# Cross attention with a second, transposed set of scores in place of transposed probabilities

## The chip, the cores and the metric

The kernel runs on the 8 cores of one Trainium2 chip. Each core takes 2 of the 16 sequences of the batch and does all six layers for them; the cores exchange nothing. The metric is the device time of the slowest core, in microseconds (us), lower is better. Matrix work is in float32, apart from the last layer, which is in bf16.

## The reference

A decoder of two blocks with normalisation behind each layer. x is 16 x 128 x 256, the context 16 x 128 x 128, with a two-dimensional position for each token. The layers are: self attention (16 heads of 16, causal), cross attention (32 heads of 8), a feed-forward layer with routed low-rank experts; then latent attention (16 heads), cross attention again (32 heads of 8, other weights), a ternary feed-forward layer. The change touches the two cross attention layers. For one sequence each computes

```python
q  = rope(x @ Wq, pos)                    # 128 x 32 heads x 8
k, v = split(ctx @ Wkv)                   # k = rope(k, pos)
s  = einsum('qhd,khd->hqk', q, k) / sqrt(8)
p  = softmax(s, axis=-1)                  # exp(s - rowmax) / rowsum
o  = einsum('hqk,khd->qhd', p, v)         # 128 x 256
x  = layernorm(x + o @ Wout + bout)
```

## The kernel before

**Layout.** T = 128 tokens of a sequence lie on the 128 partitions. The 32 heads of a cross layer are worked in 8 groups of HG = 4. All eight PSUM banks are given out by hand: s_bank (banks 0, 1) for scores, pT_bank (2, 3) for transposed probabilities, pv_bank (4, 5) for the outputs, front (6) for projections and their transposes, back (7) for the output projection.

**One group of a cross layer.** S (line 555): one matmul of a 64-row tile, queries as the stationary operand, against 512 columns of kdiag, in which the keys of four heads stand side by side, each masked to its own rows (GpSimd makes them, line 1359, four per sequence). Groups g and g+1 sit on rows 0 to 63 and 64 to 127. A float32 matmul is two instructions in the trace, so S of two groups shows as x4. R (line 1058): VectorE takes the row maxima. M (line 1066): VectorE subtracts them into SBUF. X (line 841): ScalarE takes the exponential. PT (line 564): TensorE transposes the four 128x128 tiles, ScalarE copies them back in two pieces (line 850). PV (line 588): four matmuls, each with 32 columns of v_cross (eight of v and a one, which gives the row sum) as the stationary operand, each to its own 32 PSUM partitions; ScalarE copies the result (line 858). PO (line 595) transposes it, and VectorE divides by the row sum (lines 1101, 1103). After the last group oT (line 611) transposes the 256 outputs, ScalarE copies them, and y (line 633) multiplies with Wout; VectorE adds the residual (z, line 1115), takes statistics (lines 1119 to 1126), GpSimd raises the variance to the power -1/2 (line 1374), and VectorE writes the normalised x (xn, line 1130).

**Before a group can run.** kx (line 484) projects the keys, VectorE rotates them (lines 1010, 1016), GpSimd adds the two halves (line 1345), kT (line 490) transposes them, ScalarE copies, GpSimd expands them to kdiag. v (line 454), xT, q (line 467), qT (line 474) follow in the same way; all of them share the bank front, one after the other.

**Order.** Each engine runs its instructions in order. The order is written by hand in SCHEDULE, one line for each pair of layer and sequence; a name is a step, its digit the group, "<" and ">" say that the step belongs to the sequence before or after. walk() goes through this one list for each engine and emits the instructions that the step has there. So a wait of one step holds up all that stands behind it on the same engine. GpSimd's steps go through the same list: kdiag, the rstd, the residual. Weight products of the latent layer (prep0 to prep5, lines 646 and 651) are put into the first cross layer, the rounding of the last layer's weights (ternary, lines 1083 to 1087) into the latent and second cross layer. All DMAs go through SP's queue, in the order in which they are written.

## Time and profile before

| | |
|---|---|
| median of 3 runs | 260.51 us (259.2 to 261.03) |
| the profiled execution | 257.71 us |
| its span on the slowest core (core 6) | 255.6 us |
| spans of the eight cores | 251.2 to 255.6 us |
| busy, TensorE | 215.6 us (84%) |
| busy, VectorE | 174.2 us (68%) |
| busy, ScalarE | 120.5 us (47%) |
| busy, GpSimd | 68.4 us (27%) |
| DMA, of 16 engines | 22% |

In the rows PE is TensorE (PEld its weight loads), DVE is VectorE, ACT is ScalarE, POOL is GpSimd, SP the queue that issues DMAs. Busy PE holds the latency of a matmul too, so the time from one start to the next says more than the sum. The span runs from the first to the last instruction of a core; 2.1 us of the execution lie outside it.

### The profile page before, as it was taken

What the parts mean: (1) busy time and instruction counts of PE and PEld (TensorE: products, weight loads), DVE (VectorE), ACT (ScalarE), POOL (GpSimd) and SP (SyncE); (2) the same over time, 40 slices, a digit from 0 to 9 for tenths busy, and PEclk for the clock granted to TensorE, in tenths of its full rate; (3) what the DMA queues carried; (4) which work ended last, traced back from release to release, by engine and by line L of the source; (5) the groups of instructions that cost most, each with busy time, mean ns of one, the idle gap of its engine ahead of it and who ended that gap; (6) DMA issues with size and microseconds to landing.
All of it is one profiled execution on the core that took longest, in us unless ns stands there. A gap on an engine that the chain in (4) does not pass through costs nothing.

```text
span 255.6 us, 4323 instructions; the slowest of 8 cores (251.2 to 255.6 us)
## 1 busy us (share of the span) xinstructions
PE 215.6 (84%) x1448; PEld 145.3 (57%) x1448; DVE 174.2 (68%) x450; ACT 120.5 (47%) x289; POOL 68.4 (27%) x91
## 2 busy tenths in 40 slices
PE   8489997898999899888898899989898899683662
PEld 8134454465645458767786789878574355351131
DVE  0296465685668862684488665797898857769983
ACT  2045444347665574676323253334345465644450
POOL 3044017216201000501473033465317300012111
PEclk9999997999999999999999999999999979979555
DMA  5689999200040019300000000000005000000001
GB/s 97 185 188 320 329 277 319 95 0 0 3 164 0 4 67 268 162 0 3 0 1 4 0 0 3 0 3 0 0 0 190 0 0 3 0 0 3 1 0 41
DMA packets 9365, 17.43 MB, mean 68 GB/s; under 512 B 4256, under 2 KB 6560, under 8 KB 8320
## 3 DMA queue, kind: packets, MB, share of 16 engines
q1 hardware_dynamic: 9344, 17.16, 22.4%
q8 instruction: 12, 0.20, 0.3%
q14 instruction: 9, 0.07, 0.1%
HBM read 16.89 MB, written 0.26 MB: 67 GB/s over the span
## 4 chain that ended last, share of the span: by engine, by line
PE 53%; DVE 23%; issue 9%; ACT 6%; POOL 5%; DMA 3%; SPq 0%; POOLq 0%; DVEq 0%; ACTq 0%
PE bank L555 10%; PE bank L564 7%; PE bank L588 6%; DVE row_max L1058 3%; PE bank L728 3%; PE bank L520 3%; PE bank L524 3%; DVE shifted L1066 3%; DMA w_self<-in_self_qkv 3%; PE bank L633 2%; PE bank L693 2%; POOL kdiag L1359 2%; PE bank L463 2%; DVE xs L1130 2%; PE bank L583 2%
## 5 line engine op out<-in xcount | busy, mean ns | idle before, releaser
L1058 DVE TENSOR_REDUCE row_max<-bank 128x4 f32<-128x512 f32 x48 | 32.8, 684 | 12.0 <-PE bank L555 10.6
L841 ACT ACTIVATE probs<-shifted 128x512 f32<-128x512 f32 x48 | 30.3, 632 | 20.1 <-DVE shifted L1066 19.4
L1066 DVE TENSOR_TENSOR shifted<-bank,row_max 128x512 f32<-128x512 f32 x48 | 33.2, 691 | 4.2
L850 ACT COPY probsT<-bank 128x256 f32<-128x256 f32 x96 | 30.7, 370 | 5.4 <-PE bank L564 5.0
L564 PE MATMUL bank<-ident,probs 128*128 128x128 f32 x192 | 32.5, 294 | 0.0
L555 PE MATMUL bank<-kdiag,qkT 64*128 64x512 f32 x80 | 30.8, 640 | 0.8 <-DVE shifted L1066 0.6
L1374 POOL TENSOR_TENSOR rs<-var,minus_half 128x1 f32<-128x1 f32 x12 | 6.6, 548 | 88.5 <-DVE var L1126 88.5
L564 PEld LDWEIGHTS bank<-ident,probs 128*128 128x128 f32 x192 | 22.1, 148 | 9.1 <-issue 7.1
L858 ACT COPY ov_sb<-bank 128x128 f32<-128x128 f32 x40 | 10.6, 265 | 25.3 <-PE bank L588 24.6
L588 PE MATMUL bank<-probsT,v_cross 128*32 128x128 f32 x256 | 17.0, 300 | 5.9 <-ACT probsT L850 5.1
L1359 POOL TENSOR_TENSOR kdiag<-qkT,cross_mask 128x512 f32<-128x512 f32 x16 | 17.2, 1106 | 3.2 <-ACT qkT L809 3.2
L1101 DVE RECIPROCAL rec<-bank 128x4 f32<-128x4 f32 x48 | 8.5, 176 | 13.7 <-PE bank L595 12.6
L588 PEld LDWEIGHTS bank<-probsT,v_cross 128*32 128x32 f32 x256 | 7.6, 112 | 13.1 <-issue 7.0
L1391 POOL TENSOR_TENSOR kdiag<-kdiag 128x512 f32<-128x512 f32 x8 | 10.6, 1324 | 14.4 <-DVE kdiag L1053 7.3
L555 PEld LDWEIGHTS bank<-kdiag,qkT 64*128 64x128 f32 x80 | 8.6, 184 | 8.1 <-issue 4.6
L1103 DVE TENSOR_TENSOR o_sb<-bank,rec 128x32 f32<-128x32 f32 (+2 forms) x48 | 11.3, 235 | 1.7
L595 PE MATMUL bank<-ident,ov_sb 128*128 128x128 f32 x40 | 12.2, 305 | 0.0
L1345 POOL TENSOR_TENSOR qk<-rot_a,rot_b 128x256 f32<-128x256 f32 x4 | 3.8, 952 | 25.3 <-DVE rot_b L1016 25.3
L595 PEld LDWEIGHTS bank<-ident,ov_sb 128*128 128x128 f32 x40 | 5.9, 148 | 7.6 <-issue 6.1
L1130 DVE TENSOR_SCALAR xs<-z,mv,rs 128x256 f32<-128x256 f32 x12 | 7.0, 586 | 4.6 <-POOL rs L1374 4.6
L520 PE MATMUL bank<-qcT,w_cat 128*128 128x128 f32 x64 | 8.8, 281 | 1.4 <-issue 0.9
L693 PE MATMUL bank<-xT,w_lora_w 128*128 128x128 f32 x64 | 9.8, 275 | 0.0
(206 smaller groups left out, 427.0 us busy)
## 6 DMA issues: line engine op xcount, KB each, us to landing
raw<-in_lat_o SPq DMA_DIRECT2D x1, 2048.0 KB, 19.1
w_lora_w<-in_lora_w SPq DMA_DIRECT2D x1, 1280.0 KB, 21.2
raw<-in_lat_kv SPq DMA_DIRECT2D x1, 1024.0 KB, 9.6
w_lora_w<-in_lat_q SPq DMA_DIRECT2D x1, 1024.0 KB, 12.4
w_lora_w<-in_lora_w SPq DMA_DIRECT2D x1, 1024.0 KB, 5.8
raw<-in_bit_gate SPq DMA_DIRECT2D x1, 1024.0 KB, 6.9
raw<-in_bit_val SPq DMA_DIRECT2D x1, 1024.0 KB, 12.3
raw<-in_bit_out SPq DMA_DIRECT2D x1, 1024.0 KB, 14.3
```

Source lines behind the costliest of these rows:

```text
L520: mm = pe.matmul(front[:, j * T:(j + 1) * T], w_cat[:, HG * g + j, 0:128], qcT[:, s, :], start=True, stop=True)
L555: mm = pe.matmul(sbank[:, :], qkT[rows, s, g * 2 // ph.groups, :], keys.rearrange("p h t -> p (h t)"), start=not ph.causal, stop=True)
L564: mm = pe.transpose(pT_bank[j // 2][:, j % 2 * T:(j % 2 + 1) * T], probs[:, g % 2, j, :], ident[:, :])
L588: mm = pe.matmul(pv_bank[g % 2][OVW * j:OVW * (j + 1), 0:T], v[:, s, h * step:h * step + OVW], probsT[:, g % 2, j, :], start=True, stop=True)
L595: pe.transpose(pv_bank[g % 2][:, T:2 * T], ov_sb[:, g % 2, :], ident[:, :]).then_inc(sem["po_ps"], 1)
L693: pe.matmul(bank[q][:, f * T:(f + 1) * T], w["lora_w1"][:, c, cols], xT[:, s, c, :], start=(f == 0 and c == 0), stop=False, skip_group_che ...
L841: nc.scalar.activation(probs[:, g % 2, :, :], shifted[:, g % 2, :, :], ACT.Exp, scale=float(ph.scale)).then_inc(sem["p_exp"], 1)
L850: nc.scalar.copy(probsT[:, g % 2, 2 * j:2 * j + 2, :].rearrange("p h t -> p (h t)"), pT_bank[j][:, 0:2 * T]).then_inc(sem["pT_sb"], 1)
L1058: V.tensor_reduce(row_max[:, g % 2, :], s_bank[g % 2][:, :].rearrange("p (h t) -> p h t", h=HG), AX_X, ALU.max).then_inc(sem["row_max"], 1)
L1066: V.tensor_tensor(shifted[:, g % 2, :, :], s_bank[g % 2][:, :].rearrange("p (h t) -> p h t", h=HG), bc(row_max[:, g % 2, :], 2, T), ALU.su ...
L1130: V.tensor_scalar(xs[:, (ph.index + 1) % 2, s, :], z[:, s, :], mv[:, s, 0:1], rs[:, s, :], ALU.subtract, ALU.mult).then_inc(sem["xn_ready" ...
L1359: P.tensor_tensor(kdiag[:, s, HG * g:HG * (g + 1), :], bc(qkT[:, s, 2 + chunk, :], 1, HG), bc(mask, 2, T), ALU.mult).then_inc(sem["k_diag" ...
```

## The change

For the cross layers alone, the probabilities are no longer computed with the query on the partition and then transposed. Instead:

- S is computed as before, but only for the row maxima: four matmuls of 32 rows at a time (a quad of four groups, one bank each, banks 0 to 3), two quads per sequence. R writes minus the maximum into gaps that are left between the values of q (qx: value, gap, value, gap, ...); the gaps of the keys (kx) are filled with ones.
- kE transposes the keys with their gaps (four transposes, one copy), E0 and E1 transpose the queries with their gaps (two transposes and a copy each), and GpSimd expands the latter into four tiles qdiag.
- C multiplies keys by expanded queries, with the gap rows in the contraction: the result is the score with the key on the partition, the row maximum already subtracted. Two groups per step, in 64-row tiles, to banks 0 and 1 or 2 and 3. X takes the exponential straight from PSUM into probsT. M, PT and their copies are gone.
- PV writes each group to its own 8 of 32 rows by a zero-padded v (v_pad) and accumulates four groups in one bank; a second set of four matmuls with padded ones gives the row sums beside it. N (two per sequence) takes the reciprocal over 128x128 and the product, and its result is already oT. PO, oT and their copies are gone for the cross layers.
- The weights of the second cross layer share the tiles of the first, and are loaded once the first no longer needs them.
- SCHEDULE is rewritten; the keys of the second sequence are prepared (kx, kT) one unit earlier.

```diff
 SCHEDULE (the lines of the first cross layer; ">>" is two units on)
+    "X1 PT0 <PO3 S2 S3 <oT0 R2 >kx M2 PV0 <y <stats X2 <var <xn PT1 >kT R3 M3 >kE >v >xT PO0 PV1 X3 PT2 >q PO1 PV2 "
+    "PT3 PO2 PV3 >qT >S0 PO3 >R0 >R1 oT0 >R2 >R3 y >S1 >E0 stats >R4 var >R5 xn >>kx >R6 >R7 >>kT",
+
+    "C0 X0 E1 X1 C1 PV0 PV1 X2 X3 >kE >v C2 >xT PV2 PV3 X4 X5 C3 N0 >q PV4 PV5 X6 X7 prep0 >qT PV6 PV7 N1 >S0 prep1 "
+    ">R0 >R1 y stats >R2 var >R3 xn >S1 >E0 >R4 >R5 >R6 >R7 prep2",
+
+    "C0 X0 E1 X1 C1 PV0 PV1 X2 X3 >xT C2 PV2 PV3 >ru0 X4 X5 >ru1 C3 N0 PV4 PV5 >ru2 X6 X7 prep3 PV6 >ru3 PV7 >ru4 "
+    "prep4 N1 >zT prep5 >spread",
 SCHEDULE (the lines of the second cross layer)
+    "X1 >kx PT0 <oT1 <ternary2 ternary3 S2 R2 M2 ternary4 >kT <y <stats <var PV0 <xn >kE >v X2 PT1 S3 R3 M3 >xT "
+    "PV1 X3 PT2 >q PV2 PT3 >qT PV3 >S0 oT0 >R0 >R1 oT1 >R2 >R3 y >S1 >E0 stats >R4 var >R5 xn >>kx >R6 >R7 "
+    ">ternary5 >>kT",
+
+    "C0 X0 E1 X1 C1 PV0 PV1 X2 X3 >kE >v ternary6 C2 >xT PV2 PV3 X4 X5 C3 N0 >q PV4 PV5 X6 X7 >qT ternary7 PV6 PV7 "
+    "N1 >S0 >R0 >R1 y stats >R2 var >R3 xn >S1 >E0 >R4 >R5 >R6 >R7",
+
+    "C0 X0 E1 X1 C1 PV0 PV1 X2 X3 >quant0 C2 PV2 PV3 X4 X5 >quant1 C3 N0 PV4 PV5 X6 X7 ternary8 >quant2 >quant3 PV6 "
+    "PV7 N1 >xqT",
@@ SP
-            load_weights(4)
...
+            sp.wait_ge(sem["y_ps"], cross0.at("y_ps", NB - 1))
+            sp.wait_ge(sem["xb_ready"], cross0.at("xb_ready", NB - 1))
+            load_weights(4)
+
+            sp.wait_ge(sem["y_ps"], latent.at("y_ps", NB - 1))
@@ TensorE
-                        pe.wait_ge(sem["kT_sb"], ph.at("kT_sb", s))
+                        pe.wait_ge(sem["kE_sb"], ph.at("kE_sb", s))
...
+                def kE_step(s, ph=ph):
+                    pe.wait_ge(sem["kT_sb"], ph.at("kT_sb", s))
+                    pe.wait_ge(sem["gaps"], ph.at("gaps", s))
+                    for c in range(4):
+                        mm = pe.transpose(front[:, c * T:(c + 1) * T],
+                                          kx[s][:, 64 * c:64 * c + 64, :].rearrange("p x e -> p (x e)"), ident[:, :])
+                    mm.then_inc(sem["kE_ps"], 1)
+                def S_quad(s, i, ph=ph):
+                    before = (ph, s - 1) if s else (phases[ph.index - 1], NB - 1)
+                    if i:
+                        pe.wait_ge(sem["row_max"], ph.at("row_max", s, QG - 1))
+                    elif before[0].kind == "cross":
+                        pe.wait_ge(sem["p_exp"], before[0].at("p_exp", before[1]))
...
+                    for r in range(QG):
+                        rows = slice(32 * r, 32 * r + 32)
+                        keys = kdc[s][rows, HG * i:HG * i + HG, :]
+                        mm = pe.matmul(bank[r][:, :], qkT[rows, s, i, :], keys.rearrange("p h t -> p (h t)"),
+                                       start=True, stop=True)
+                def C_step(s, p, ph=ph):
+                    pe.wait_ge(sem["q_diag"], ph.at("q_diag", s, p))
+                    if p == 0:
+                        pe.wait_ge(sem["kE_sb"], ph.at("kE_sb", s))
+                    if p < 2:
+                        pe.wait_ge(sem["row_max"], ph.at("row_max", s, QG + 2 * p + 1))
+                    else:
+                        pe.wait_ge(sem["p_exp"], ph.at("p_exp", s, 2 * p - 3))
+                    for h in range(2):
+                        rows = slice(64 * h, 64 * h + 64)
+                        mm = pe.matmul(bank[2 * (p % 2) + h][:, :], kTx[s][rows, p, :],
+                                       qdiag[s][rows, p, :, :].rearrange("p j t -> p (j t)"), start=True, stop=True)
+                def PV_cross(s, g, ph=ph):
...
+                    for j in range(HG):
+                        c0 = PAD + 32 * (16 * i + 4 * j + r) - 8 * r
+                        pe.matmul(o_bank[32 * j:32 * j + 32, 0:T], v_pad[:, s, c0:c0 + 32], probsT[:, g % 2, j, :],
+                                  start=(r == 0), stop=(r == QG - 1), skip_group_check=True)
+                    for j in range(HG):
+                        mm = pe.matmul(o_bank[32 * j:32 * j + 32, T:2 * T], ones_pad[:, PAD - 8 * r:PAD - 8 * r + 32],
+                                       probsT[:, g % 2, j, :], start=False, stop=(r == QG - 1),
+                                       skip_group_check=True)
@@ y, cross layers
+                            pe.wait_ge(sem["o_T"], ph.at("o_T", s))
+                            pe.wait_ge(sem["z_ready"], ph.at("z_ready", s, -1))
+                            if ph.index == 1:
+                                pe.wait_ge(prep_sb, Y_PREPS[s])
@@ ScalarE
+                def X_cross(s, g, ph=ph):
+                    act.wait_ge(sem["st_ps"], ph.at("st_ps", s, g // 2))
+                    act.wait_ge(sem["pv_ps"], ph.at("pv_ps", s, g - 2))
+                    nc.scalar.activation(probsT[:, g % 2, :, :].rearrange("p j t -> p (j t)"), bank[g % 4][:, :],
+                                         ACT.Exp, scale=float(ph.scale)).then_inc(sem["p_exp"], 1)
@@ VectorE
+                    V.tensor_reduce(qx[s][:, 32 * g:32 * g + HG, 1], bank[g % QG][:, :].rearrange("p (h t) -> p h t", h=HG),
+                                    AX_X, ALU.max, negate=True).then_inc(sem["row_max"], 1)
+                def N_step(s, i, ph=ph):
+                    dve.wait_ge(sem["pv_ps"], ph.at("pv_ps", s, QG * i + QG - 1))
+                    V.reciprocal(den_rec[:, :], pv_bank[i][:, T:2 * T]).then_inc(sem["den_rec"], 1)
+                    dve.wait_ge(sem["den_rec"], ph.at("den_rec", s, i))
+                    V.tensor_tensor(oT[:, s, i, :], pv_bank[i][:, 0:T], den_rec[:, :], ALU.mult).then_inc(sem["o_T"], 1)
@@ GpSimd
-            P.memset(v_cross[:, :, :], 1.0).then_inc(filled, 1)
+            P.memset(v_pad[:, :, :], 0.0).then_inc(filled, 1)
...
+                    pool.wait_ge(sem["kx_ps"], ph.at("kx_ps", s))
+                    P.memset(kx[s][:, :, 1], 1.0).then_inc(sem["gaps"], 1)
+                    P.memset(qx[s][:, :, 1], 0.0).then_inc(sem["gaps"], 1)
                     pool.wait_ge(sem["kx_read"], ph.at("kx_read", s))
...
+                def E_step(s, i, ph=ph):
+                    pool.wait_ge(sem["mT_sb"], ph.at("mT_sb", s, i))
+                    for p in (2 * i, 2 * i + 1):
+                        P.tensor_tensor(qdiag[s][:, p, :, :], bc(qTx[s][:, p, :], 1, HG),
+                                        bc(cross_mask[:, HG:2 * HG], 2, T), ALU.mult).then_inc(sem["q_diag"], 1)
```

## Rows read from the trace of the kernel before

**Rows 1.** The page, chain that ended last: shares of the span by engine.
```profile
PE 53%; DVE 23%; issue 9%; ACT 6%; POOL 5%; DMA 3%; SPq 0%; POOLq 0%; DVEq 0%; ACTq 0%
```
**Rows 2.** Busy time by stretch; each stretch starts at a first row maximum.
```profile
48.90:97.10 48.20, 44.13 (x343) 26.21 (x343) 34.84 (x106) 29.25 (x81) 7.88 (x10) 1.00 0.12 40
183.20:229.10 45.90, 40.12 (x282) 23.13 (x282) 35.32 (x92) 25.64 (x72) 8.91 (x10) 0.93 0.08 27
```
Columns: length; busy PE, PEld, DVE, ACT, POOL, with instructions; granted clock of TensorE; DMA share, GB/s.

**Rows 3.** Timeline of the first cross layer: start, us, engine, line, operation, count.
```profile
57.33 0.59 PE L588 MATMUL bank<-probsT,v_cross 128*32 128x128 f32 x8 [0.45 <-DVE o_sb L1103]
57.85 0.66 PE L564 MATMUL bank<-ident,probs 128*128 128x128 f32 x4
58.44 1.13 PE L555 MATMUL bank<-kdiag,qkT 64*128 64x512 f32 x4
59.50 0.48 PE L454 MATMUL bank<-w_cross_kv,ctxT 128*128 128x256 f32 x1
...
63.37 1.03 PE L467 MATMUL bank<-w_cross_q,xT 128*128 128x256 f32 x4
...
65.34 0.73 POOL L1340 TENSOR_TENSOR qk<-rot_a,rot_b 128x256 f32<-128x256 f32 x1 [3.50 <-DVE rot_b L1016]
```
**Rows 4.** Chain that ended last, second cross layer: two row maxima, one loop apart.
```profile
216.16 0.68 DVE row_max L1058
...
220.98 0.68 DVE row_max L1058
```
**Rows 5.** Timeline of VectorE: first row maximum of each layer's second sequence.
```profile
71.35 0.68 DVE L1058 TENSOR_REDUCE row_max<-bank 128x4 f32<-128x512 f32 x1
...
203.45 0.68 DVE L1058 TENSOR_REDUCE row_max<-bank 128x4 f32<-128x512 f32 x1
```
**Rows 6.** Groups by line and form: count, busy us, mean ns, idle before and releaser.
```profile
L1066 DVE TENSOR_TENSOR shifted<-bank,row_max 128x512 f32<-128x512 f32 x48 | 33.2, 691 | 4.2
L1058 DVE TENSOR_REDUCE row_max<-bank 128x4 f32<-128x512 f32 x48 | 32.8, 684 | 12.0 <-PE bank L555 10.6 <-PE bank L550 1.3
L564 PE MATMUL bank<-ident,probs 128*128 128x128 f32 x192 | 32.5, 294 | 0.0
L555 PE MATMUL bank<-kdiag,qkT 64*128 64x512 f32 x80 | 30.8, 640 | 0.8 <-DVE shifted L1066 0.6 <-issue 0.2
L850 ACT COPY probsT<-bank 128x256 f32<-128x256 f32 x96 | 30.7, 370 | 5.4 <-PE bank L564 5.0
L841 ACT ACTIVATE probs<-shifted 128x512 f32<-128x512 f32 x48 | 30.3, 632 | 20.1 <-DVE shifted L1066 19.4
L1359 POOL TENSOR_TENSOR kdiag<-qkT,cross_mask 128x512 f32<-128x512 f32 x16 | 17.2, 1106 | 3.2 <-ACT qkT L809 3.2
L1101 DVE RECIPROCAL rec<-bank 128x4 f32<-128x4 f32 x48 | 8.5, 176 | 13.7 <-PE bank L595 12.6 <-PE bank L583 0.9
L1374 POOL TENSOR_TENSOR rs<-var,minus_half 128x1 f32<-128x1 f32 x12 | 6.6, 548 | 88.5 <-DVE var L1126 88.5
...
L1010 DVE TENSOR_TENSOR rot_a<-bank,cos_x 128x256 f32<-128x256 f32 x8 | 3.4, 421 | 5.4 <-PE bank L467 3.9 <-PE bank L484 1.5
```
**Rows 7.** Timeline and groups: y of the latent layer, prep0, and prep2 to prep5.
```profile
188.19 3.62 PE L633 MATMUL bank<-w_vo,oT 128*128 128x256 f32 x16
...
53.60 2.00 PE L646 MATMUL bank<-raw,w_lora_w 128*128 128x64 f32 x16
...
L651 PE MATMUL bank<-raw 128*64 128x256 f32 x32 | 4.3, 392 | 0.0
```
**Rows 8.** Busy time by stretch and timeline, around a fall of the granted clock.
```profile
201.55:204.96 3.41, 2.76 (x12) 0.82 (x14) 2.44 (x6) 1.40 (x4) 0.02 (x1) 0.99 0.00 0
204.97:208.38 3.41, 3.40 (x25) 2.22 (x26) 2.36 (x7) 2.18 (x6) 0.00 (x0) 0.51 0.00 0
...
205.49 1.12 PE L564 MATMUL bank<-ident,probs 128*128 128x128 f32 x4
206.82 0.88 PE L588 MATMUL bank<-probsT,v_cross 128*32 128x128 f32 x8
```

More of the change, by code:

```diff
@@ L37 @@
 HG = 4
+QG = 4
+PAD = 24
 PVW = 96
@@ L473, in qkT_step @@
                     for c in range(4 if ph.kind == "self" else 2):
-                        mm = pe.transpose(front[:, c * T:(c + 1) * T], qk[:, s, c, :], ident[:, :])
+                        rows = qk[:, s, c, :] if ph.kind == "self" else qx[s][:, c * 128:(c + 1) * 128, 0]
+                        mm = pe.transpose(front[:, c * T:(c + 1) * T], rows, ident[:, :])
                     mm.then_inc(sem["qkT_ps"], 1)
@@ new lines, in E_step @@
+                def E_step(s, i, ph=ph):
+                    pe.wait_ge(sem["qk_sb"], ph.at("qk_sb", s))
+                    pe.wait_ge(sem["gaps"], ph.at("gaps", s))
+                    pe.wait_ge(sem["row_max"], ph.at("row_max", s, QG * i + QG - 1))
+                    before = (ph, s - 1) if s else (phases[ph.index - 1], NB - 1)
+                    name = "o_T" if before[0].kind == "cross" else "o_norm"
+                    pe.wait_ge(sem[name], before[0].at(name, before[1]))
+                    for c in range(2):
+                        mm = pe.transpose(pv_bank[i][:, (2 + c) * T:(3 + c) * T],
+                                          qx[s][:, 128 * i + 64 * c:128 * i + 64 * c + 64, :].rearrange("p x e -> p (x e)"),
+                                          ident[:, :])
+                    mm.then_inc(sem["mT_ps"], 1)
@@ L927, in _ @@
                     "xT": xT_step, "sines": sines, "v": v_step, "qkT": qkT_step, "qT": qkT_step,
-                    "kT": kT_step, "down": down, "cT": cT, "Q": Q, "X": X, "PT": PT,
+                    "kT": kT_step, "down": down, "cT": cT, "Q": Q, "X": X_cross if ph.kind == "cross" else X, "PT": PT,
+                    "kE": kE_step, "E": E_step,
                     "PV": PV, "oT": oT_step, "prep": prep, "ru": ru, "zT": zT_step, "spread": spread_step,
@@ L1293, in _ @@
                     "angles": angle_step, "sines": sines, "v": v_step, "qk": first(qk_step), "q": first(qk_step),
-                    "kx": kx_step, "down": first(down), "norm": norm, "Q": Q, "R": row_maximum, "M": shift, "y": y_step,
+                    "kx": kx_step, "down": first(down), "norm": norm, "Q": Q,
+                    "R": row_max_cross if ph.kind == "cross" else row_maximum, "N": N_step, "M": shift, "y": y_step,
                     "stats": stats_step, "var": var_step, "xn": xn_step,
@@ L1355, in kT_step @@
                     pool.wait_ge(sem[name], ph.at(name, s))
-                    for g in range(ph.groups // 2):
-                        chunk = g * 4 // ph.groups
-                        mask = self_mask[:, :] if ph.kind == "self" else cross_mask[:, g % 2 * HG:(g % 2 + 1) * HG]
+                    for g in range(2):
+                        chunk = g
+                        mask = self_mask[:, :] if ph.kind == "self" else cross_mask[:, 0:HG]
                         P.tensor_tensor(kdiag[:, s, HG * g:HG * (g + 1), :], bc(qkT[:, s, 2 + chunk, :], 1, HG),
@@ L1412, in _ @@
                     {"lora": "xT", "cross": "qT"}.get(ph.kind, "v"): residual, "qk": qk_step, "q": qk_step,
-                    "kx": kx_step, "kT" if ph.kind == "cross" else "qkT": kT_step, "down": down, "var": var_step,
+                    "kx": kx_step, "E": E_step, "kT" if ph.kind == "cross" else "qkT": kT_step, "down": down, "var": var_step,
                     "norm": norm, "vl": vl_and_residual, "Q": Q, "residual": residual, "D": mix_hidden,
@@ L1469, in cross_columns @@
     for chunk in range(2):
-        for half in range(2):
+        for r in range(QG):
             for odd in range(2):
-                for k in range(8):
-                    head = 16 * chunk + 8 * (k // HG) + HG * half + k % HG
-                    cols += [head * CROSS_D + 2 * j + odd for j in range(CROSS_D // 2)]
+                for j in range(HG):
+                    head = 16 * chunk + 4 * j + r
+                    cols += [head * CROSS_D + 2 * k + odd for k in range(CROSS_D // 2)]
     return np.array(cols)
```

116 lines of the change are left out of this document (80 added, 36 removed), and 30 rows, old and new, of the table SCHEDULE.

## The prediction

> **What bounds the kernel now.** Read first the shares of the chain that ended last: 53% of it runs through TensorE, 23% through VectorE [rows 1]. Then the two stretches that the change rewrites, in the busy times by stretch: the first cross layer from its first row maximum to the next layer's first matmul takes 48.2 us, the second 45.9 us, and TensorE is busy for 44.1 and 40.1 us of them, VectorE for 35 and 35, ScalarE for 29 and 26, GpSimd for 8 and 9 [rows 2]. So TensorE is what the stretches are short of. But how it is busy matters: in the timeline, PV holds it 0.52 us (57.33 to 57.85), four transposes 0.59, a pair of score matmuls 1.06 (58.44 to 59.50), in strict order [rows 3]. Where nothing else fills the gaps, two groups take one loop of S, R, M, X, PT, PV: from the row maximum at 216.16 to that at 220.98, 4.82 us [rows 4]. The two sequences of a layer take 22.4 and 25.8 us in the first cross layer (R0 at 48.9 and 71.35) and 20.3 and 25.6 us in the second (183.2 and 203.45) [rows 2, 5].
>
> **Prices.** All by execution 257.7 us (span 255.6, and 2.1 outside it); the median of the runs, 260.5, is 1.1% above it, and I scale the result by that at the end.
>
> Removed, per sequence (8 groups): 8 subtractions of 0.69 on VectorE, 16 copies of 0.37 on ScalarE, 32 probability transposes (8 times 0.59 on TensorE), half the time of the score sets (four pairs of 1.06 become two sets of four, 2.1 us less), the 8 PO and the final output transposes (some 1.2) [rows 3, 6]. TensorE: 4.7 + 2.1 + 1.2 = 8.0 us less.
>
> Added on TensorE: the second scores C, four pairs of the very form of the old S, 4 x 1.06 = 4.2; kE 0.6; E0 and E1 0.4 each; and the row-of-ones half of PV. That half has no row. Below, it costs its columns only: 128 are a quarter of the 512 that take 1.06, some 0.22 with the fixed part left out; above, a full PV of 0.59 [rows 3, 6]. I take 0.22, as it stands in the same tile mode right behind its twin and nothing is waited for between them; then a pair of PVs holds TensorE 1.25 and four pairs 5.0 against 8 x 0.59 = 4.7. TensorE adds 5.9 and loses 8.0: 2.1 us less per sequence, 8.4 in all.
>
> The set of four 32-row score matmuls has no row either. Below: 1.06, as two 64-row tiles run side by side at that; above: 2.12, if they go two by two [rows 3]. I take 1.06, since the two-tile rows show that sharing costs nothing.
>
> The Trainium skill, "TensorE: Matmul & The Clock Gate", Part 3, gives 3.07 times for four row tiles, not four. By that a set would take 1.06 x 4 / 3.07 = 1.38, an estimate from the page, and the 8 sets 2.6 us more. No row here shows four row tiles; the sum does without it.
>
> Added elsewhere: GpSimd expands 6 tiles instead of 4 (1.04 to 1.11 each) and fills two strips of 256; ScalarE copies kE (0.63, as for 512 columns) and E0, E1 (0.37 each); VectorE takes two reciprocals over 128 columns, somewhere between 0.18 (4 columns) and 0.69 (512 columns of another operation) [rows 6]. I take 0.6 and 0.3 for the product; N1 then ends with S0 and stays hidden, and costs at most 0.3 if it is slower. The wider fill of v_pad (2,096 columns for 640) is at most 3 us on GpSimd by the 0.69 per 512, at the start, where the chain waits for the first weights by DMA, 3% of it or 7 us [rows 1, 6]: nothing. The weights of the second cross layer, four issues, now stand in SP's queue behind three of 1 MB and a wait for the first cross layer's y, near 100 us; they are wanted at some 165 us, and behind them only the last bias is queued: nothing.
>
> **Where it lies on the path.** Score set and C set use the same four PSUM banks, so a sequence no longer interleaves maximum and product: first all row maxima, then all of C, X, PV. I walk the new order by the waits, in four parts per layer.
>
> *First R0 to first C0, first cross layer.* R0 to R3 4 x 0.69 = 2.75; S1 1.1; E0 0.4; copy 0.4. Then GpSimd has two expansions (2.1) ahead of the rstd (0.55), so xn (0.42) is late, behind it in VectorE's queue the rotation of the next sequence's kx (0.85), then GpSimd's add (0.73), and kT (0.4), which TensorE has ahead of C0: 9.9 us [rows 3, 6]. In the second cross layer oT0, its copy, oT1 and its copy (4 x 0.6) and y (3.5) come before S1: 2.4 + 3.5 + 1.1 + 0.4 + 0.4 + 2.1 + 0.55 + 0.42 + 0.85 + 0.73 + 0.4 = 12.9 [rows 3, 6, 7].
>
> *C0 to the next sequence's R0.* C 4.2, PV 5.0, E1 0.4, kE 0.6, v 0.5, xT 0.4, q 1.0, qT 0.4, S0 1.1: 13.6. v waits for ScalarE's kE copy, which stands behind X2 and X3: 0.9. qT waits for rotation and add (64.40 to 66.07, 1.7 us) with 1.25 of PV to cover it: 0.4. Together 14.9; with the first weight product (prep0, 2.0, less the 0.4 that it covers) 16.5 in the first cross layer [rows 3, 7].
>
> *R0 to C0 of the second sequence.* R0 to R3 2.75 with z, statistics and variance (3 x 0.42) between: 4.0; S1, E0, copy, first expansion 3.0: 7.0. In the first cross layer prep1, its copy and y (2.0 + 0.6 + 1.1) come before z: 3.7 + 3 x 0.42 + 2 x 0.69 + 3.0 = 9.3 [rows 3, 6, 7].
>
> *C0 to the next layer.* C, PV, E1 9.6, waits for X 0.4, xqT 0.3: 10.3. In the first cross layer xT, ru, zT and spread (2.1), three products of 1.08 (4.3 us for four) and no wait to speak of: 15.0 [rows 7].
>
> First cross layer: 9.9 + 16.5 + 9.3 + 15.0 = 50.7 against 48.2. Second: 12.9 + 14.9 + 7.0 + 10.3 = 45.1 against 45.9 [rows 2]. Together +1.7. The latent layer loses two of four expansions ahead of its rstd on GpSimd: up to -0.6, which I take. After the second cross layer VectorE is the bound, and nothing changes.
>
> **The clock.** The granted clock is 1.00 in the first cross stretch and 0.93 in the second [rows 2]. It fell to 0.51 (1.2 GHz) from 204.97 to 208.38, behind a stretch with TensorE busy for 2.76 us but only 0.82 of weight loads [rows 8]. There four transposes took 1.12 instead of 0.66 and PV 0.88 instead of 0.59 [rows 3, 8]. Before there are two such falls in the cross stretches, each worth about 0.9. After, each of the four R parts leaves TensorE 3 to 5 us with a few small transposes, and behind it comes C0, a pair that would take 2.1 instead of 1.06. I count four falls at 1.2 us, 4.8 - 1.8 = +3.0 (bounds: 0, and eight falls at 1.7, +12).
>
> The Trainium skill says the same in "TensorE: Matmul & The Clock Gate", Part 1: an idle array falls back to half its clock. By that rule the R parts, with TensorE nearly idle, speak against this change; the row at 204.97 agrees as far as it goes.
>
> Sum: 257.7 + 1.7 - 0.6 + 3.0 = 261.8, 1.6% above the execution before; scaled to the median, 264.5 us.
>
> **Rivals.**
> *A. Faster: TensorE's total rules (0.27).* If the serial parts overlap better than I walk them, the stretches shrink with TensorE's work, 4 x 2.1 = 8.4 us: 249.3, scaled 252.0. For it: TensorE is busy for 90% of both stretches [rows 2], and the second sequence of a layer, which now runs at 4.8 us for two groups [rows 4], becomes much shorter even in my walk (7.0 + 10.3 = 17.3 for 25.6). Against it: four banks shared by S and C, and kT and kE ahead of C0 and v in TensorE's order. It decides once the R parts drop below some 6 us in the mean (9.8 in my walk).
> *B. No change (0.25): the walk holds and the clock does not fall more than before.* 258.8, scaled 261.6. For it: the first cross layer never fell below 1.00 [rows 2].
> *C. Much slower (0.10): tiles don't share.* Score sets two by two, +8.5: 270.3, scaled 273.2; the ones half at 0.59 adds 32 x 0.37 = 11.8 more. Against it: pairs do share [rows 3].
> *Forecast (0.38): 264.5, own range 261.5 to 270.*
>
> **How the numbers follow.** One per cent is about what a measurement of this kernel can tell from no change. Faster by over 1%: A, 0.27. Within 1%: B, 0.25. Slower: forecast and C, 0.48. The range takes in A to 252 and C to 275.
>
> **What would show it.** Right: first row maximum to first C0 near 10 and 13 us; C0 to next R0 near 15; TensorE idle behind kT and kE; more stretches with a clock near 0.5 between 50 and 90 and between 185 and 215 us; VectorE's and ScalarE's busy time down by some 30 us each without the span following. Wrong: C0 starting within 6 us of R0 (A), PEclk at 9 throughout the cross layers (B), a score set over 1.4 us (C).

## The result, and the profile after

The changed kernel takes 278.88 us (median of four runs), the kernel before 259.86 beside it: ratio 1.064, 95% interval 1.055 to 1.073. That is slower, as forecast, but outside every range of the forecast (264.5, 261.5 to 270 for itself, 252 to 275 with its rivals). Now and then one half of the chip runs at a lower clock whatever the kernel, as in two of these four times (the others are 275.8 and 277.4 us); the ratios leave such runs out, and where too few are left for a ratio (e4, e5, e6, e8, e10, e11) the stretches of single cores are read instead.

The page of the changed kernel, from its chain and its groups; line 942 is X, 1175 R, 562 C, 533 the score quad, 575 and 578 the two halves of PV, 1181 the reciprocal.

```profile
PE 58%; DVE 17%; issue 8%; ACT 7%; POOL 5%; DMA 2%; SPq 0%; POOLq 0%; DVEq 0%; ACTq 0%
...
L942 ACT ACTIVATE probsT<-bank 128x512 f32<-128x512 f32 x32 | 17.9, 596 | 20.1 <-PE bank L578 12.9
L1181 DVE RECIPROCAL den_rec<-bank 128x128 f32<-128x128 f32 x8 | 7.6, 956 | 30.6 <-PE bank L578 30.5
L562 PE MATMUL bank<-kdiag 64*128 64x512 f32 x64 | 23.2, 811 | 1.6 <-POOL kdiag L1482 1.6
...
L1175 DVE TENSOR_REDUCE rot_a<-bank 128x4 f32<-128x512 f32 x32 | 20.5, 681 | 4.6 <-PE bank L533 4.6
L533 PE MATMUL bank<-kdiag,qkT 32*128 32x512 f32 x64 | 11.2, 774 | 5.7 <-DVE rot_a L1175 5.0
```

The chain runs through TensorE for 58% where it was 53% [rows 1], although by the prediction's count TensorE has less to do. A reason shows in C: the same form as the old S, but 811 ns in the mean where S took 640 [rows 6]. The spans of some cores:

```profile
core 0: 275.6 us, clock 0.903
core 1: 266.0 us, clock 0.913
...
core 7: 267.7 us, clock 0.900
```

The eight cores do the same work and differ in what happens at the start (below), so each stretch is read on a core that started without delay. Busy time by stretch, core 1 of the changed kernel: the two cross layers, the stretch between them, the tail, then four stretches inside the cross layers. Columns as in [rows 2].

```profile
47.50:100.10 52.60, 42.08 (x425) 22.75 (x426) 23.64 (x67) 16.47 (x36) 14.48 (x18) 0.90 0.06 21
187.60:239.60 52.00, 38.21 (x369) 19.18 (x368) 25.97 (x53) 13.90 (x29) 16.58 (x18) 0.84 0.07 24
100.10:187.60 87.50, 78.87 (x580) 68.58 (x579) 58.34 (x133) 38.23 (x78) 29.02 (x36) 1.00 0.12 48
239.60:266.00 26.40, 12.73 (x54) 5.91 (x54) 20.69 (x52) 9.01 (x14) 5.01 (x6) 0.64 0.03 10
55.70:62.60 6.90, 5.76 (x24) 2.08 (x28) 1.46 (x4) 1.84 (x4) 4.72 (x5) 0.51 0.00 0
83.00:86.40 3.40, 3.40 (x13) 1.25 (x12) 2.23 (x4) 0.96 (x2) 2.04 (x2) 0.50 0.00 0
...
199.10:205.90 6.80, 5.38 (x16) 1.73 (x20) 4.82 (x7) 1.85 (x4) 4.93 (x5) 0.50 0.00 0
223.00:233.20 10.20, 8.62 (x52) 2.96 (x44) 3.22 (x8) 2.44 (x5) 4.76 (x5) 0.50 0.01 2
```

The same four stretches of the kernel before, core 2:

```profile
46.20:94.20 48.00, 43.92 (x342) 26.05 (x342) 34.77 (x106) 29.31 (x81) 7.90 (x10) 1.00 0.15 53
180.50:224.90 44.40, 37.47 (x282) 21.82 (x284) 35.33 (x92) 25.46 (x72) 8.93 (x10) 1.00 0.10 28
94.20:180.50 86.30, 77.52 (x567) 67.94 (x570) 59.53 (x135) 37.20 (x76) 32.34 (x36) 1.00 0.07 22
224.90:251.20 26.30, 12.63 (x55) 5.88 (x54) 20.40 (x52) 9.34 (x15) 5.01 (x6) 0.66 0.03 11
```

VectorE lost 11 and 9 us of work in the two cross layers, ScalarE 13 and 12 (the prediction had some 30 each), and the layers grew all the same: +4.6 and +7.6 us. The first row maximum comes 1.3 us later and the stretch between the layers is 1.2 longer; 14.8 us in all (266.0 - 251.2). In both cross layers TensorE now runs at 0.5 (1.2 GHz) in two stretches, 27.3 us for the four together, where this core of before has none. How the first one comes about, in the timeline of TensorE and GpSimd:

```profile
50.03 1.14 PE L533 MATMUL bank<-kdiag,qkT 32*128 32x512 f32 x8 [0.36 <-DVE rot_a L1175]
51.10 0.44 PE L546 MATMUL bank<-ident,rot_a 128*128 128x128 f32 x2
51.37 0.60 PE L500 MATMUL bank<-w_cross_kv,ctxT 128*128 128x256 f32 x2
56.84 0.70 PE L506 MATMUL bank<-ident,qk 128*128 128x128 f32 x2 [4.86 <-POOL qk L1475]
57.47 2.08 PE L562 MATMUL bank<-kdiag 64*128 64x512 f32 x4
...
52.02 2.04 POOL L1482 TENSOR_TENSOR kdiag<-kdiag,cross_mask 128x512 f32<-128x512 f32 x2 [6.91 <-ACT kdiag L912]
54.02 0.55 POOL L1511 TENSOR_TENSOR rs<-var,minus_half 128x1 f32<-128x1 f32 x1
```

TensorE waits 4.86 us for kT's input, the clock falls at 55.7 inside that wait, and C0 behind it takes 2.0 us instead of 1.06. The score quad is held 1.07 us (50.03 to 51.10), as a pair was.

### The profile page after: what moved, and what is told of

The parts are those of the page before. It is cut to its first block, busy times and chain, and to the rows that moved or that the text cites. A ratio compares the mean times of both kernels' runs of the same rounds, so it can differ in the third digit from the quotient of the medians.

```text
span 275.6 us, 4364 instructions; the slowest of 8 cores (265.8 to 275.6 us)
## 1 busy us (share of the span) xinstructions
PE 220.2 (80%) x1625; PEld 142.4 (52%) x1632; DVE 152.9 (55%) x370; ACT 97.3 (35%) x201; POOL 79.4 (29%) x109
## 4 chain that ended last, share of the span: by engine, by line
PE 58%; DVE 17%; issue 8%; ACT 7%; POOL 5%; DMA 2%; SPq 0%; POOLq 0%; DVEq 0%; ACTq 0%
PE bank L562 8%; PE bank L645 4%; PE bank L533 4%; PE bank L727 3%; PE bank L575 3%; PE bank L478 3%; PE bank L822 3%; PE bank L610 3%; PE bank L614 3%; PE bank L578 2%; DMA w_self<-in_self_qkv 2%; PE bank L787 2%; PE bank L654 2%; POOL kdiag L1482 2%; PE bank L745 2%
## 5 line engine op out<-in xcount | busy, mean ns | idle before, releaser
L942 ACT ACTIVATE probsT<-bank 128x512 f32<-128x512 f32 x32 | 17.9, 596 | 20.1 <-PE bank L578 12.9
L562 PE MATMUL bank<-kdiag 64*128 64x512 f32 x64 | 23.2, 811 | 1.6 <-POOL kdiag L1482 1.6
L1482 POOL TENSOR_TENSOR kdiag<-kdiag,cross_mask 128x512 f32<-128x512 f32 x16 | 16.3, 1038 | 28.3 <-ACT kdiag L912 28.3
L1175 DVE TENSOR_REDUCE rot_a<-bank 128x4 f32<-128x512 f32 x32 | 20.5, 681 | 4.6 <-PE bank L533 4.6
L1168 DVE TENSOR_REDUCE row_max<-bank 128x4 f32<-128x512 f32 x16 | 11.0, 686 | 7.8 <-PE bank L645 4.7
L1528 POOL TENSOR_TENSOR kdiag<-kdiag 128x512 f32<-128x512 f32 x8 | 10.6, 1325 | 14.4 <-DVE kdiag L1163 7.3
L950 ACT ACTIVATE probs<-shifted 128x512 f32<-128x512 f32 x16 | 10.0, 629 | 10.9 <-DVE shifted L1190 10.0
L959 ACT COPY probsT<-bank 128x256 f32<-128x256 f32 x32 | 10.4, 371 | 6.0 <-PE bank L654 5.8
L1190 DVE TENSOR_TENSOR shifted<-bank,row_max 128x512 f32<-128x512 f32 x16 | 11.0, 690 | 1.2
L1467 POOL TENSOR_TENSOR rot_a<-rot_a,rot_b 128x256 f32<-128x256 f32 x4 | 3.9, 968 | 25.4 <-DVE rot_b L1126 25.4
L645 PE MATMUL bank<-kdiag,qkT 64*128 64x512 f32 x16 | 10.9, 765 | 0.3
L654 PE MATMUL bank<-ident,probs 128*128 128x128 f32 x64 | 10.9, 296 | 0.0
## 6 DMA issues: line engine op xcount, KB each, us to landing
raw<-in_lat_kv SPq DMA_DIRECT2D x1, 1024.0 KB, 10.2
raw<-in_bit_out SPq DMA_DIRECT2D x1, 1024.0 KB, 10.2
```

The costliest lines, as they stand in the source:

```text
L562: mm = pe.matmul(bank[2 * (p % 2) + h][:, :], kTx[s][rows, p, :], qdiag[s][rows, p, :, :].rearrange("p j t -> p (j t)"), start=True, stop= ...
L645: mm = pe.matmul(sbank[:, :], qkT[rows, s, g * 2 // ph.groups, :], keys.rearrange("p h t -> p (h t)"), start=not ph.causal, stop=True)
L654: mm = pe.transpose(pT_bank[j // 2][:, j % 2 * T:(j % 2 + 1) * T], probs[:, g % 2, j, :], ident[:, :])
L942: nc.scalar.activation(probsT[:, g % 2, :, :].rearrange("p j t -> p (j t)"), bank[g % 4][:, :], ACT.Exp, scale=float(ph.scale)).then_inc(s ...
L1168: V.tensor_reduce(row_max[:, g % 2, :], s_bank[g % 2][:, :].rearrange("p (h t) -> p h t", h=HG), AX_X, ALU.max).then_inc(sem["row_max"], 1)
L1175: V.tensor_reduce(qx[s][:, 32 * g:32 * g + HG, 1], bank[g % QG][:, :].rearrange("p (h t) -> p h t", h=HG), AX_X, ALU.max, negate=True).the ...
```

## The experiments

All start from the changed kernel unless said otherwise. The theory from the first profile: the clock falls cost most of what the forecast lacked. Its rivals: the serial order itself is longer than walked, with kT and rstd queued badly; or the change moves the start of the kernel.

**e0: nothing altered.**

> The changed kernel again, with nothing altered. In its first profile four cores (0, 3, 4, 6) ran at the low clock level inside the self-attention layer and reached the first row maximum at 52 to 57 us instead of 47.5 to 49; the four others show only what the change does to the cross layers (266 to 268 us against 252 to 254). Theory 1 (chance of that execution): a second execution has another set of late cores, or none; the time stays 276 to 281. Theory 2 (the change itself moves the start): the same cores, or more than half of them, are late again. Either way cross layer 0 should take 52 to 54 us and cross layer 1 51 to 52 us (first row maximum to the layer's end), 10 to 17 us at the low level in each.

276.3 us, ratio 1.067 (1.054 to 1.081). One core had the long low stretch at the start, not four: theory 1. The cross layers take 52 to 54 and 51 to 52 us again. Counted over the 15 profiles of kernels with the changed start (the first among them), 23 of 120 cores had 10 us or more at the low level before the first row maximum (core 0 of the first profile is counted by its matmuls, 2.07 us for a pair where core 1's take 1.12, since its clock record begins at 27.4 us); of the kernel before and of e6, which has its start, 3 of 16, all in e6. Both are 19%: nothing speaks for the change as their cause.

**e1: extra matmuls in the idle times of TensorE.**

```diff
-... xn >>kx >R6 >R7 >>kT        (first sequence, both layers)
+... xn >>kx >F0 >R6 >R7 >>kT
-... y stats >R2 var             (second sequence, both layers)
+... y stats >R2 >F1 var
-... >S1 >E0 >R4                 (second sequence, cross layer 1)
+... >S1 >E0 >F2 >R4
+for _ in range({0: 18, 1: 8, 2: 9}[k]):
+    pe.matmul(back[:, 384:512], ones[:, :], ones[:, :], start=True, stop=True)
```

> Extra matmuls (128x128, in a corner of PSUM that is free then) are put in TensorE's own queue where it stands idle in the changed kernel: 18 behind kx and ahead of the next sequence's row maximum work, 8 behind the residual transpose of the second sequence, 9 behind the first expansion of cross layer 1. They compute nothing that is used. Theory 1 (clock): the falls to the low level at 56 to 63 and 83 to 86 us, and 199 to 206 and 223 to 233 us, cost most of what was not forecast, 8 to 9 of the 13 us per core; with fillers the low level in the cross layers goes from 24 to 34 us per core to under 12, and the time falls to 270 to 273. Theory 2 (order): the longer path is the serial order itself (score maximum, rstd, kT), the clock only follows; the low level shrinks but the time stays within 1.5% of the changed kernel, 276 to 281, or rises a little by the extra instructions.

263.7 us, ratio 1.021 (1.012 to 1.030): 12.6 us less than e0 beside it (12.1 by the ratios), more than theory 1 gave it. Core 1, the cross layers, and the extra matmuls (line 868) ahead of kT and C0:

```profile
47.00:96.00 49.00, 43.92 (x476) 27.59 (x477) 23.66 (x67) 16.29 (x36) 14.47 (x18) 1.00 0.07 23
183.60:229.60 46.00, 39.80 (x439) 25.57 (x438) 25.95 (x53) 13.59 (x29) 16.78 (x18) 1.00 0.08 27
...
51.31 4.18 PE L868 MATMUL bank<-ones 128*128 128x128 f32 x36
56.35 0.51 PE L506 MATMUL bank<-ident,qk 128*128 128x128 f32 x2 [0.85 <-POOL qk L1481]
56.78 1.13 PE L562 MATMUL bank<-kdiag 64*128 64x512 f32 x4
...
59.51 0.40 PE L578 MATMUL bank<-probsT,ones_pad 128*32 128x128 f32 x8
59.73 0.40 PE L575 MATMUL bank<-probsT,v_pad 128*32 128x128 f32 x8
```

Nothing was taken away and work was added, and the layers take 49.0 and 46.0 us instead of 52.6 and 52.0: 9.6 us were the clock. It is not this core alone: cross layer 0 takes 49.0 or 49.1 us on all eight cores, where the first profile has 52.5 to 53.4. kT still comes 9.3 us behind the first row maximum, as without the extra matmuls; only what follows it runs at full speed.

**e4: only the 18 ahead of kT.**

> Of the three sets of extra matmuls only the 18 ahead of the late kT stay (one place in each cross layer's first sequence). With all three the time was 263.7 us, with none 276.3. Theory 1 (every gap costs on its own): the falls at 56 to 63 and 199 to 206 us go, those at 83 to 86 and 223 to 233 us stay; cross layer 0 takes about 51 us (49.0 with all, 53 with none) and cross layer 1 about 49 to 50 (46.0 and 51.7), the time 269 to 271. Theory 2 (one fall leads to the next, since a slow TensorE makes the others wait): without the first fall the second doesn't come either; the time stays within 1% of 263.7.

On core 0 cross layer 0 takes 50.0 us and cross layer 1 48.4 (49.0 and 46.0 with all three sets), with 3.4 and 6.8 us at the low level. Theory 1: each idle time costs on its own. The forecast counted four falls, and on core 1 of the first profile four there are.

**e3: rstd ahead of GpSimd's expansions.**

```diff
-... y >S1 >E0 stats >R4 var >R5 xn
+... y >S1 stats var >E0 >R4 >R5 xn
```

> rstd and its negative mean for the second sequence are put ahead of GpSimd's two 2 us expansions of the row sums (62.59 to 64.6 us on core 0), so the normalised input and with it kT can come 2 us earlier; the expansions come later by under 1 us. Theory 1 (the wait of kT for GpSimd is on the path): 1.5 to 2 us less in each cross layer, the time 273 to 276. Theory 2 (clock): kT starts earlier, but idle time ahead of it is replaced by idle time behind it; within 1%.

272.0 us, ratio 1.048 (1.036 to 1.060), 4.3 less than e0 beside it (5.0 by the ratios) and a little more than either theory gave. **e5** does the same with the clock held:

> All three sets of extra matmuls, and rstd of the second sequence ahead of GpSimd's two expansions, which alone gave 272.0 against 276.3 us. Theory 1 (that gain was order: kT 2 us earlier on the path): with the clock held the gain stays, 1.5 to 2.5 us in all, the time 261 to 262.5. Theory 2 (that gain was clock: a shorter idle time of TensorE avoided part of a fall): with the clock already held nothing is left of it, 263 to 264.5.

```profile
49.60:97.50 47.90, 43.69 (x476) 27.54 (x477) 23.80 (x67) 16.32 (x36) 14.50 (x18) 1.00 0.06 24
185.00:230.10 45.10, 39.53 (x438) 25.60 (x439) 25.59 (x53) 13.75 (x29) 16.44 (x18) 1.00 0.09 28
```

These are the cross layers on core 2. Their first sequences take 24.3 and 27.8 us (e1, core 1: 25.4 and 28.9), the second ones are unchanged. So 1.1 us per layer was order, 2.2 in all. The rest of e3's gain I put down to the clock: on its core 0 cross layer 0 has 6.8 us at the low level, where core 1 of the first profile has 10.3.

**e2: kx of the second sequence behind C1, kT behind C2** (its kE, v, xT and q move back with them).

> kx and kT of the second sequence go back from ahead of the first transposed score block (C0) to behind C1 and C2, so C0 doesn't queue behind a kT that waits 5.3 and 4.9 us for the normalised input (GpSimd's add). Theory 1 (queueing): row maximum to C0 falls from 11.2 to about 6 us in both cross layers of the first sequence and the time falls by 6 to 10 us, to 269 to 273. Theory 2 (clock, or the work just moves): C0 starts earlier, but the second sequence's k, kT and row maximum come later by as much, so the stretch from C0 to the next row maximum grows from 17.3 to over 21 us, and the time stays within 1% (276 to 281).

274.5 us, ratio 1.060 (1.051 to 1.069), 1.9 less than e0 beside it, whose interval overlaps: nearer to theory 2. C0 came 5.6 us behind the first row maximum, but E1 then waits, and the clock falls in that wait instead. Core 0 (first row maximum at 47.6):

```profile
53.19 1.13 PE L562 MATMUL bank<-kdiag 64*128 64x512 f32 x4 [1.58 <-POOL kdiag L1482]
56.54 0.66 PE L546 MATMUL bank<-ident,rot_a 128*128 128x128 f32 x2 [2.22 <-DVE rot_a L1175]
57.13 2.08 PE L562 MATMUL bank<-kdiag 64*128 64x512 f32 x4
```

**e8, e12, e10: kE behind the first score quad.** For the first sequence of each cross layer, on top of e5 (e10: of e3, without extra matmuls).

```diff
-... R3 M3 >kE >v >xT ... >qT >S0 PO3 >R0
+... R3 M3 >v >xT ... >qT PO3 >S0 >kE >R0
-... <xn >kE >v X2 ... PV3 >S0 oT0 >R0
+... <xn >v X2 ... PV3 >S0 oT0 >kE >R0
+ v of that sequence waits for kT's copy, kE for qT's, the next kx for kE's
```

> As the filled kernel with rstd first, and two moves at the entry into each cross layer: the four transposes of the interleaved key (kE) of the first sequence go from ahead of v, xT and q to behind the first score block, and the last output transpose of the self layer goes ahead of that block. In the changed kernel the first row maximum comes at 47.0 us on undisturbed cores (before 45.3 to 45.9) and the LoRA and latent stretch takes 87.5 us (before 86.3), 1.2 to 1.6 us each that the walk of the prediction, which began at the first row maximum, didn't contain. Theory 1 (kE on the path to q): both come back, the first row maximum at 45.5 to 46 and the stretch at 86.3 to 86.8, the undisturbed cores at 251.5 to 252 (254 without), time 259 to 260, level with the kernel before. Theory 2 (the entry waits for the self layer's last work or for GpSimd): under 0.5 us each.

In e8 (core 0) the first row maximum comes at 45.9 us and the stretch between the layers takes 86.2: theory 1. e12 is the same kernel again.

> The filled kernel with rstd first and kE behind the first score block again, since only one of its six times was undisturbed (259.0, beside 258.0 and 259.5 of the kernel before). If its parts are as in its trace (first row maximum at 45.9 us, 47.9, 86.2 and 44.9 us for the two cross layers and the stretch between, 26.4 tail), it is level with the kernel before: ratio 0.995 to 1.01.

```profile
46.30:94.20 47.90, 43.91 (x481) 27.75 (x480) 23.69 (x66) 16.84 (x37) 14.48 (x18) 1.00 0.07 23
180.40:225.20 44.80, 39.91 (x442) 25.86 (x440) 25.32 (x53) 13.99 (x30) 16.45 (x18) 1.00 0.08 28
94.20:180.40 86.20, 78.25 (x576) 68.18 (x575) 58.40 (x134) 37.64 (x77) 28.99 (x36) 1.00 0.14 48
```

Core 5: the stretches are as expected, but the ratio is not: 1.020 (1.011 to 1.030). What was left, e13 looks for.

> The three moves of order (rstd first, kE behind the first score block, output transpose ahead of it) without any extra matmuls: what the order alone gives when TensorE's clock is left as it is. With rstd first alone the time was 272.0. Theory 1 (clock decides): 269 to 272, still 8 to 10 us above the same order with the extra matmuls, low level in the cross layers 20 to 34 us per core. Theory 2 (order decides): within 4 us of the filled one.

```profile
45.50:95.50 50.00, 41.19 (x428) 22.57 (x427) 23.71 (x66) 16.90 (x37) 14.50 (x18) 0.93 0.07 22
181.70:231.10 49.40, 37.50 (x372) 19.48 (x371) 26.19 (x53) 14.20 (x29) 16.47 (x18) 0.86 0.07 25
```

e10 took 271.4 us in its profiled execution. Its core 5 takes 50.0 and 49.4 us for the cross layers, at a clock of 0.93 and 0.86, where e12's takes 47.9 and 44.8: the same order, 6.7 us apart, with nothing different but the extra matmuls and the clock that they hold.

**e9: half of the reciprocal** (on top of e5; the other 64 tokens are divided by the sums of the first 64).

> As the filled kernel with rstd first, but the reciprocal of the softmax denominators is taken on 64 of the 128 columns and used for both halves (so half of the tokens are divided by another token's sum). The 128x128 reciprocal took 0.956 us in the trace where the prediction took 0.6; by half the columns it should take about 0.5. If it stands on the path at each sequence's end (behind the last probabilities times values, ahead of the output projection), each cross layer gets 0.5 to 0.9 us shorter; if TensorE's other work covers it, under 0.2 us.

The reciprocal took 557 ns instead of 956, and the layers 48.0 and 44.7 us on core 1 (e5: 47.9 and 45.1). Nothing came of it within 0.4 us; it is hidden, as the forecast had it.

**e6 and e7: extra matmuls in the tail** (28 and 14 of them, in the kernel before and in e5).

> The kernel before with 28 and 14 extra matmuls in the idle times of TensorE in the feed-forward tail, a stretch that the change doesn't touch and that runs at the low level for 18 to 22 of its 26.5 us in both kernels. If the price per microsecond at the low level is that of the cross layers (9.7 us for about 30 us, 0.3 each), holding the clock from 232 us on gives 3 to 5 us: 254.5 to 256.5 against 259. If the tail is set by VectorE and ScalarE, under 1%. Its eight cores also show how often the start of the kernel before is late (none of eight had the long low stretch at 11 to 25 us; the changed kernel 4, 1, 0, 1 and 4 of eight in five executions).

> The changed kernel with all that helped: the three sets in the cross layers, rstd ahead of the expansions, and the two sets in the tail. If the parts add up: 262 less 3 to 5, 257 to 259, level with the kernel before and 2 to 3 us above the kernel before with the same filled tail. If that difference to the filled kernel before is under 1 us, the order of the changed kernel costs nothing once the clock is held.

The tail of e6 (core 3), then of e7 (core 1):

```profile
224.70:251.20 26.50, 18.57 (x140) 14.19 (x140) 20.66 (x52) 9.34 (x15) 5.02 (x6) 0.90 0.03 11
...
227.80:254.10 26.30, 18.09 (x138) 14.04 (x138) 20.79 (x52) 9.08 (x14) 5.02 (x6) 0.94 0.03 11
```

The clock rose from 0.66 to 0.90 and 0.94, and the tail stayed at 26.3 to 26.5 us. A price per microsecond at the low level, as I had carried it over from the cross layers, does not hold here: in the tail VectorE is busy for 20.7 of 26.5 us and TensorE for 12.6 without the extra matmuls. e7 came to 1.021 (1.008 to 1.034), not level as I had expected with that price.

**e11 and e14: kT behind C1 with the clock held.**

> As the last filled kernel (rstd first, kE behind the first score block), and kx and kT of the second sequence back behind C1, with the extra matmuls moved to where TensorE is then idle: 10 behind E0, 16 between C0 and E1. Without extra matmuls this move took about 1 us off the first sequence of cross layer 0 (27.0 against 28.0) and nothing off cross layer 1. Theory 1 (kT was on the path, the clock ate its gain): 1 to 2 us less in each cross layer, the undisturbed cores at 248 to 250, the time 256 to 258, below the kernel before (259). Theory 2 (C1 waits for VectorE's four reductions of the second score block either way): within 0.5 us per layer, 259.

The first sequence took 26.6 us instead of 24.3, but that was my mistake in sizing. An extra matmul is two instructions, 0.24 us and not 0.12, and the 16 between C0 and E1 held back E1 (core 2, first row maximum at 45.7):

```profile
51.91 1.13 PE L567 MATMUL bank<-kdiag 64*128 64x512 f32 x4
52.97 3.84 PE L873 MATMUL bank<-ones 128*128 128x128 f32 x32
56.65 0.38 PE L551 MATMUL bank<-ident,rot_a 128*128 128x128 f32 x2
```

> As e11 (kT behind C1) with 5 instead of 10 extra matmuls ahead of C0, 8 instead of 16 between C0 and E1, and 7 instead of 9 in the last place. In e11 they were too many: C0 came 6.2 us and E1 10.9 us behind the first row maximum, without them (e2) 5.6 and 8.9. So 2 of e11's 26.6 us were theirs. Theory 1 (kT was on the path): the first sequence of cross layer 0 takes 23 to 23.8 us, under the 24.3 of e12. Theory 2 (C1 waits for VectorE either way, and kT in the C part costs there what it saves here): 24.4 to 25, no better than e12; falls of the clock would show as more.

24.2 us for the first sequence of cross layer 0, 28.7 in cross layer 1, where e13 takes 24.0 and 27.5; ratio 1.005 (1.001 to 1.010). The first lies between the two theories' numbers and the second speaks for theory 2: what the move saves ahead of C0 it costs in the C part, and kT early, as the change has it, is the better place by 0.2 and 1.2 us.

**e13: fewer extra matmuls.**

```diff
-FILLERS = {0: 18, 1: 8, 2: 9}
+FILLERS = {0: 14, 1: 8, 2: 7}
```

> As e12, with 14 instead of 18 extra matmuls ahead of kT and 7 instead of 9 ahead of C0 of cross layer 1. In e12's trace (core 5) GpSimd's add was done at 54.10 us and kT started at 54.60 behind the extra matmuls, and C0 at 215.37 behind them with its first expansion done at 214.95: they cost 0.4 to 0.5 us at three places. Each extra matmul is two instructions and holds TensorE 0.23 us. If the clock stays, 1.2 to 1.4 us less: 23.8 and 27.4 us for the first sequences, 16.7 for the last, undisturbed cores at 250.0 to 251.5, time 257 to 258, the ratio near 1.00. If the shorter cover lets the clock fall, each fall gives 1 to 2 us back and the time is that of e12 or above.

Ratio 1.000 (0.996 to 1.005), level with the kernel before. The clock stayed, and the three places gave 0.9 us together (24.0, 27.5 and 16.7 us, where e12 has 24.3, 27.8 and 17.1). That is less than the step from e12's ratio to this one. e12's ratio stands on few and scattered times: two of 258.2 and 262.0 us, beside three of 256.9 to 258.9 of the kernel before, and their means make it 1.008. How much of the step that explains is not shown. Core 7, stretches as above, and kT no longer behind the extra matmuls:

```profile
46.50:94.00 47.50, 43.22 (x472) 26.89 (x471) 23.68 (x66) 16.78 (x37) 14.48 (x18) 1.00 0.07 24
180.20:224.50 44.30, 39.02 (x431) 24.71 (x431) 26.17 (x53) 14.05 (x30) 16.47 (x18) 1.00 0.08 28
94.00:180.20 86.20, 78.24 (x576) 68.17 (x575) 58.35 (x133) 37.69 (x77) 29.01 (x36) 1.00 0.14 48
...
54.35 0.51 PE L509 MATMUL bank<-ident,qk 128*128 128x128 f32 x2 [0.29 <-POOL qk L1486]
```

**A wait that the quickest cores don't have.** In every profile of a kernel with the changed order some cores take longer for the stretch between the layers. Behind the last of the latent layer's weight products (prep5) SP issues three transfers of 1 MB, among them bit_out, which ScalarE converts in the next layer. The new SCHEDULE has prep5 at the end of the cross layer, the old one in its last loops, so the transfers start later against the layers: at 101.16 us, 1.1 behind the layer's end, on core 1 of the first profile, at 90.18, 4.0 ahead of it, on core 2 of before. Then core 5 of e0, its wait and its stretch between the layers:

```profile
90.18 0.43 SPq L405 DMA_DIRECT2D raw<-in_bit_out  x1
...
101.16 0.43 SPq L416 DMA_DIRECT2D raw<-in_bit_out  x1
...
ACT w_self L988 <- DMA raw<-in_bit_out: 3.6, 1, 3.6
...
102.60:193.30 90.70, 80.48 (x580) 70.19 (x579) 58.32 (x133) 38.08 (x78) 28.98 (x36) 0.98 0.15 46
```

That is 3.2 us more than the 87.5 of core 1 of the first profile. 45 of the 120 cores with the changed order lie over 0.5 us above the shortest such stretch of their kind (87.5, or 86.2 with kE moved), 43 of them by at most 4.3 us; the 16 cores of before and e6 have 86.2 or 86.3 us and no such wait. The time is that of the slowest core, so this adds to it in some executions, in e12 and e13 too (up to 2.2 and 3.2 us). No run put prep5 back, so that its place is the cause is argued.

On the quickest cores 14.6 of the 14.8 us are placed (sums of the stretches, core 1 of after 266.0, of e1 256.0, e12's core 5 251.7, e13's core 7 250.9, before 251.2):

| cause | shown by | us |
|---|---|---|
| TensorE at 1.2 GHz behind its idle times in the cross layers | after to e1, the two layers | 9.6 |
| rstd behind two expansions in GpSimd's queue | e1 to e5 | 2.2 |
| kE ahead of v, xT and q, the self layer's last transpose behind S0 | e5 to e12: first row maximum, stretch between | about 2 |
| the extra matmuls' own delay (part of e1 only) | e12 to e13 | 0.8 |

The last row is in e1 and not in the changed kernel, so the clock there costs these 0.8 us more than the 9.6, about 10.4.

## Why the prediction was wrong, point by point

- **The sign** was right, and so was the mechanism as far as it went: TensorE, short of work in the R parts, falls to half its clock, and the serial order gives back what the engines save. The Trainium skill ("TensorE: Matmul & The Clock Gate", Part 1) says that an idle array falls back to half its clock. The trace agrees: 0.51 from 55.7 us on, inside a wait of 4.86 us and behind it.
- **The walk held.** With the clock held (e1, core 1) its eight parts measure 9.8, 15.6, 9.2, 14.4 and 13.3, 15.6, 7.2, 9.9 us (first R0 to C0, C0 to next R0, and so on), against 9.9, 16.5, 9.3, 15.0 and 12.9, 14.9, 7.0, 10.3 in the forecast. In sum 95.0 for 95.8; no part is off by more than 0.9. Some of that is luck, in terms that cancel: e1 holds 0.8 us of the extra matmuls, and four pairs of PV, taken at 5.0, hold TensorE 4.0 (59.27 to 60.28 for one pair), while the C part of cross layer 1 is 0.7 longer than walked all the same. In the changed kernel itself R0 to C0 took 10.0 and 13.5, but C0 to the next R0 17.9 and 17.8.
- **The term that failed is the clock, "four falls at 1.2 us, 4.8 - 1.8 = +3.0".** The count was right, the size was not. A fall was priced as one C0 and a few transposes; the stretches at 1.2 GHz last 3.4 to 10.2 us, and the dense work behind each idle time, C, PV and the projections, all runs in them. Measured: 9.6 us, 2.4 per fall, above the upper price of 1.7 too, and 10.4 with the 0.8 of the table's last row. Nor was there much to subtract: the two falls of before cost at most 1.5 us (cross layer 1 takes 44.4 without, 45.9 with them [rows 2]).
- **Terms were missing, the way into the layer first.** The walk began at the first row maximum. Ahead of it kE and its copy stand between kT and v in the one bank front, and S0 ahead of the self layer's last transpose. That is +1.3 and +1.2 us. And "up to -0.6" for the latent layer, which I took, did not come: with kE out of the way the stretch takes 86.2 us against 86.3. The late transfer of bit_out is another: the prediction put the loads of the second cross layer at nothing and did not price the three of 1 MB ahead of them, which now start later.
- **The prices.** The quad: 1.06 taken, 1.07 measured; four row tiles share as two do. By the 3.07 times of the Trainium skill ("TensorE: Matmul & The Clock Gate", Part 3) it would have been 1.38, an estimate; here the measurement decides. The ones half of PV: 0.22 taken, 0.22 measured (e1: 59.51 to 59.73). The reciprocal: 0.6 taken with 0.69 as the upper bound, 0.956 measured; outside its bounds, at no cost (e9). Small slips: a pair of PVs is 2 x (0.52 + 0.22) = 1.48 by its own terms and not 1.25, the first of the four parts adds up to 9.7 and not 9.9, and 261.8 scaled by 1.1% is 264.7.
- **The rivals.** A falls: even at full clock and with both queue positions repaired, the layers shrink by 0.5 and 0.1 us, not by TensorE's 4.2 each. B has +1.7 for the layers at full clock, where e1 shows +2.6, 0.8 of it the extra matmuls' own; but the clock did fall, and the entry and the stretch between add 2 to 2.5 that B lacks. C falls with the quad.
- Slowest core: the four late cores of the first profile lie 4.9 to 9.6 us above core 1; such cores occur in both kernels (e0), the wait for bit_out was seen in the changed one alone. The median core of the first profile takes 269.3 us, against 253.0 before.

In short, +1.7 - 0.6 + 3.0 = +4.1 was forecast for the profiled execution; a core without delay shows +2.6 for the layers at full clock (95.0, extra matmuls included, against 92.4 of core 2 of before, which has no falls to subtract), +2.5 for the entry and the stretch between, and +9.6 for the clock.
